# A routed expert layer in 59 blocks of 128 rows instead of 33 of 256

**Profiler page.** One profiled execution on the slowest core, in us unless ns is written; L12 is line 12 of the kernel. 1 busy time (PEld: TensorE's weight loads), 2 busy tenths in 40 slices (PEclk: granted clock), 3 DMA queues, 4 the chain that ended last, 5 costly groups with the idle time before them and its releaser, 6 DMA issues. The chain is left out here.

```text
span 2153.3 us, 35021 instructions
## 1 busy us (share of the span) xinstructions
PE 1714.5 (80%) x10639; PEld 1342.5 (62%) x10640; DVE 1363.4 (63%) x3407; ACT 1014.5 (47%) x1189; POOL 422.0 (20%) x451
## 2 busy tenths in 40 slices
PE   4489689989982788769999976992698897899485
PEld 2244455555551676659999975782455685898374
DVE  4644899999998433564666664455324545788455
ACT  2423799999993233343333323540432343655121
POOL 1000000000001342521233335662001001013234
PEclk9799899999996599879999997996898899999788
DMA  2887322222241135280000004552000000301142
GB/s 72 337 309 287 86 57 57 57 57 57 57 119 40 31 94 152 71 248 1 8 13 10 10 14 145 190 186 64 0 0 23 0 0 0 81 14 55 53 105 63
DMA packets 153298, 173.52 MB, mean 81 GB/s; under 512 B 72741, under 2 KB 134173, under 8 KB 149125
## 3 DMA queue, kind: packets, MB, share of 16 engines
q1 hardware_dynamic: 137629, 130.60, 20.2%
q0 software_dynamic: 15024, 39.55, 6.0%
q10 hardware_dynamic: 576, 2.52, 0.3%
HBM read 124.21 MB, written 50.17 MB: 81 GB/s over the span
## 5 line engine op out<-in xcount | busy, mean ns | idle before, releaser
L750 ACT ACTIVATE head_loop_step<-head_loop_scores,head_loop_turn_bigd 128x1664 fp8e4<-128x1664 f32 x240 | 380.0, 1670 | 0.1
L835 PE MATMUL psum<-head_loop_masked,head_loop_parts 128*102 128x512 fp8e4 (+1 forms) x1664 | 333.7, 356 | 52.4 <-DVE head_loop_masked L791 49.8
L835 PEld LDWEIGHTS psum<-head_loop_masked,head_loop_parts 128*102 128x102 bf16 x1664 | 189.3, 133 | 192.8 <-issue 99.7
L791 DVE TENSOR_TENSOR head_loop_masked<-head_loop_step,edge 128x416 uint32<-128x416 uint32 x416 | 226.5, 582 | 7.1 <-ACT head_loop_step L750 6.4
L1242 ACT ACTIVATE cosine_probs<-psum 128x512 f32<-128x512 f32 x169 | 100.9, 597 | 208.2 <-PE psum L1403 207.1
L810 DVE TENSOR_SCALAR head_loop_step<-head_loop_scores,head_loop_negd 128x1664 uint8<-128x1664 f32 x176 | 189.6, 1077 | 0.7 <-DVE head_loop_negd L772 0.7
L1426 PEld LDWEIGHTS psum<-g_x,cosine_masked 128*128 128x128 f32 x1352 | 174.2, 191 | 12.0 <-DVE cosine_masked L1276 3.3
L1426 PE MATMUL psum<-g_x,cosine_masked 128*128 128x129 f32 x1352 | 180.9, 276 | 0.1
L1403 PE MATMUL psum<-normed_t,g_qt 128*128 (+1 forms) x684 | 177.3, 383 | 3.7 <-DVEq L1269 3.7
L1276 DVE SCALAR_TENSOR_TENSOR cosine_masked<-edge,cosine_probs 128x512 f32<-128x512 f32 (+1 forms) x169 | 120.4, 712 | 81.3 <-ACT cosine_probs L1242 40.3
L1818 PE MATMUL psum<-g_hp,weighted_weights 128*128 128x129 f32 x1352 | 159.2, 278 | 7.4 <-DVE weighted_weights L1759 7.1
(11 more groups left out here) (446 smaller groups left out, 2939.2 us busy)
## 6 DMA issues: line engine op xcount, KB each, us to landing
normed<-in_adj SPq DMA_DIRECT2D x12, 1664.0 KB, 8.8
g_a<-in_adj SPq DMA_DIRECT2D x11, 1664.0 KB, 8.8
expert_slots<-zero SPq DMA_DIRECT2D x1, 14784.0 KB, 54.4
head_loop_scores<-head_scores SPq DMA_DIRECT2D x16, 832.0 KB, 4.7
head_loop_parts<-head_parts SPq DMA_DIRECT2D x16, 663.0 KB, 7.4
head_parts<-g_xall SPq DMA_DIRECT2D x1, 5304.0 KB, 20.1
edge<-in_adj SPq DMA_DIRECT2D x3, 1664.0 KB, 10.2
f1m_rows<-expert_slots SPq DMA_DIRECT2D x33, 132.0 KB, 3.1
```

The costliest lines, as they stand in the source:

```text
L750: nc.scalar.activation(ST[:, slot, :].bitcast(FP8), SB[:, q, :], ACT.Sigmoid, bias=BT[:, q, j:j + 1], scale=BIG, saturate=False).then_inc( ...
L791: nc.vector.tensor_tensor(ME[:, (T * q + j) % MRING, :].rearrange("p (t i) -> p t i", i=P).bitcast(U32), ST[:, slot, :].rearrange("p (t i) ...
L835: last = nc.tensor.matmul(K.PS[0:C, 4 * q + b, 0:n], XH[:, q, j, :], ME[:, slot, at:at + n].bitcast(FP8), start=(j == 0), stop=(j == T - 1))
```

**Old kernel.**

| | before |
|---|---|
| median of 3 runs | 2155.12 us (2149.96 to 2155.87) |
| profiled execution, its own time | 2155.15 us |
| its span in the trace | 2153.3 us |
| PE busy over the span | 1714.5 us (80%) |
| expert stage, first row load issued | at 1308.12 us |
| expert stage, 1350 to 1380 us: PE, ACT, POOL busy | 27.42, 16.23, 20.58 us of 30 |
| same stretch: granted clock, share of DMA engines, GB/s | 1.00, 0.62, 199 |

**Computes.**

```python
def _L1_ffn_ref(...):                      # the same thing in short form
    top_vals, top_idx = jax.lax.top_k(xn @ Wg + bg, 2)
    w = softmax(top_vals)                  # (rows, 2)
    for e in range(8):                     # D = 128, H = 512
        y_e = gelu(xn @ W1[e] + b1[e]) @ W2[e] + b2[e]
        y  += y_e * w_of_expert_e          # 0 unless e is one of the two
```

**Patch.** Blocks have 128 rows, and there are 59 of them; rings have four places. SyncE issues three transfers a block (rows, weights, second bias), each behind a value that it reads from a table into a register, and GpSimd only scatters. All loops are unrolled in Python. The two products take turns between two sets of PSUM banks, and the first product of b+1 and the transpose of b+2 stand ahead of the second product of b. A row carries five notes from which two VectorE operations and a copy form share and destination, and the buffer is filled beforehand with a number beyond every node in place of zeros. The diff, cut to its core (in the stage's queues only the new lines are shown):

```diff
-SPARSE_BLOCKS = 33
-SENT = P + 4
-SLOTS1 = 8 * REGION + 8 * PAIR_BLOCK
+SPARSE_BLOCKS = (2 * T * P + 8 * (P - 1)) // P
+SENT = P + 5
+SLOTS1 = 8 * REGION + 8 * P
...
-        self.KMAX = REGION // PAIR_BLOCK
+        self.KMAX = REGION // P
...
-        notes = self.SENT[:, bass.ds(2 * i, 2), P + 1:SENT]
+        notes = self.SENT[:, bass.ds(2 * i, 2), P:SENT]
         nc.vector.tensor_copy(notes[:, :, 0], self.FIRST[:, 0, :])
-        nc.vector.tensor_copy(notes[:, :, 1], self.DEN[:])
-        link(nc.vector.tensor_tensor(notes[:, :, 2], self.EXPD[:], self.DEN[:], ALU.mult), base)
+        nc.vector.tensor_copy(notes[:, :, 3], self.DEN[:])
+        link(nc.vector.scalar_tensor_tensor(notes[:, :, 1], self.EXPD[:], 1.0, self.DEN[:], ALU.subtract, ALU.mult), base)
...
-        BLOCK, NB = PAIR_BLOCK, SPARSE_BLOCKS
-        RING, A = 3, BLOCK // P
+        BLOCK, NB = P, SPARSE_BLOCKS
+        RING = 4
         H = HT * P
-        XE = sb("rows", [P, RING, A, SENT], F32)
+        XE = sb("rows", [P, RING, SENT], F32)
         XET = sb("rows_t", [P, RING, BLOCK], F32)
         WB = sb("w", [P, RING, 2 * H + HT], F32)
         B2 = sb("b2", [P, RING, P], F32)
         G = sb("hidden", [P, RING, HT, BLOCK], F32)
-        Y = sb("results", [P, RING, A, P], F32)
-        TO, S = sb("to", [P, RING, A], I32), sb("s", [P, 4, A], F32)
+        Y = sb("results", [P, RING, P], F32)
+        HERE, TO = sb("here", [P, RING, 2], F32), sb("to", [P, RING], I32)
         in_x, in_w = [sem(f"in_x{q}") for q in range(RING)], [sem(f"in_w{q}") for q in range(RING)]
-        in_b = [sem(f"in_b{q}") for q in range(RING)]
         transposed, xt_ready, hidden, active = sem("transposed"), sem("xt_ready"), sem("hidden"), sem("active")
         summed, y_ready, stored = sem("summed"), sem("y_ready"), [sem(f"stored{q}") for q in range(RING)]
-        held, dve = sem("held"), sem("dve")
+        dve = sem("dve")
         slots, results = D["slots1"], D["landing"]
-        TURNS = NB // RING
+        def hidden_at(b, h):
+            return K.PS[:, 2 + 2 * (b % 2) + h // 2, h % 2 * P:(h % 2 + 1) * P]
         with nc.Block() as block:
 
             @block.gpsimd
             def _(pool):
...
                 for b in range(NB):
...
+                    q = b % RING
+                    pool.wait_ge(y_ready, b + 1)
+                    nc.gpsimd.indirect_dma_start(out=results, out_offset=bass.IndirectOffsetOnAxis(ap=TO[:, q:q + 1], axis=0),
+                                                 in_=Y[:, q, :], in_offset=None, bounds_check=2 * NP - 1,
+                                                 oob_is_err=False).then_inc(stored[q], 16)
                 for q in range(RING):
...
+                    pool.wait_ge(stored[q], 16 * len(range(q, NB, RING)))
 
             @block.sync
             def _(sp):
...
+                def load(b):
+                    q = b % RING
+                    base = sp.value_load(BASE_ROW[0:1, b:b + 1], min_val=0, max_val=SLOTS1 - BLOCK)
+                    sp.dma_start(XE[:, q, :], slots[bass.ds(base, BLOCK), :]).then_inc(in_x[q], 16)
+                    row = sp.value_load(WROW[0:1, b:b + 1], min_val=0, max_val=7 * P)
+                    sp.dma_start(WB[:, q, :], D[f"{name}_w"][bass.ds(row, P), :]).then_inc(in_w[q], 16)
+                    expert = sp.value_load(EXPERT[0:1, b:b + 1], min_val=0, max_val=7)
                     sp.dma_start(B2[:, q, :], D[f"{name}_b2"][bass.ds(expert, 1), :].rearrange("a d -> (a d)")
...
+                                 .partition_broadcast(P)).then_inc(in_w[q], 16)
+                for b in range(NB):
+                    if b >= RING:
+                        sp.wait_ge(y_ready, b - RING + 1)
+                    load(b)
             @block.tensor
             def _(pe):
...
+                def turn(b):
+                    q = b % RING
+                    pe.wait_ge(in_x[q], 16 * (b // RING) + 16)
+                    if b:
+                        pe.wait_ge(xt_ready, b)
+                    nc.tensor.transpose(K.PS[:, 0, 0:P], XE[:, q, 0:P], K.IDENT[:]).then_inc(transposed, 1)
+                def up(b):
+                    q = b % RING
+                    pe.wait_ge(in_w[q], 32 * (b // RING) + 32)
                     pe.wait_ge(xt_ready, b + 1)
...
+                    if b >= 2:
+                        pe.wait_ge(active, HT * (b - 1))
                     for h in range(HT):
...
+                        nc.tensor.matmul(hidden_at(b, h), WB[:, q, h * P:(h + 1) * P], XET[:, q, :],
                                          start=True, stop=True).then_inc(hidden, 1)
 
...
+                def down(b):
+                    q = b % RING
                     pe.wait_ge(active, HT * b + HT)
...
+                    if b >= 2:
+                        pe.wait_ge(y_ready, b - 1)
+                    for h in range(HT):
+                        last = nc.tensor.matmul(K.PS[:, 6 + b % 2, 0:P], G[:, q, h, :], WB[:, q, H + h * P:H + (h + 1) * P],
+                                                start=(h == 0), stop=(h == HT - 1))
                     last.then_inc(summed, 1)
 
...
+                turn(0)
+                up(0)
+                turn(1)
+                for b in range(NB):
+                    if b + 1 < NB:
+                        up(b + 1)
+                    if b + 2 < NB:
+                        turn(b + 2)
+                    down(b)
 
             @block.scalar
             def _(act):
...
+                for b in range(NB):
+                    q = b % RING
+                    if b >= RING:
+                        act.wait_ge(summed, b - RING + 1)
+                    for h in range(HT):
+                        act.wait_ge(hidden, HT * b + h // 2 * 2 + 2)
+                        nc.scalar.activation(G[:, q, h, :], hidden_at(b, h), ACT.Gelu,
+                                             bias=WB[:, q, 2 * H + h:2 * H + h + 1]).then_inc(active, 1)
 
             @block.vector
             def _(v):
                 link = Link(v, dve)
...
+                def columns(b):
                     v.wait_ge(transposed, b + 1)
...
+                    if b >= RING:
+                        v.wait_ge(hidden, HT * (b - RING + 1))
+                    nc.vector.tensor_copy(XET[:, b % RING, :], K.PS[:, 0, 0:P]).then_inc(xt_ready, 1)
+                def notes(b):
+                    q = b % RING
+                    x = XE[:, q, P:SENT]
+                    if b >= RING:
+                        v.wait_ge(stored[q], 16 * (b // RING))
+                    link(nc.vector.scalar_tensor_tensor(HERE[:, q, :], x[:, 0:1].to_broadcast([P, 2]), EXPERT_F[:, b:b + 1], x[:, 1:3],
+                                                        ALU.not_equal, ALU.mult))
+                    link(nc.vector.tensor_tensor(HERE[:, q, :], HERE[:, q, :], x[:, 3:5], ALU.add))
+                    nc.vector.tensor_copy(TO[:, q:q + 1], HERE[:, q, 1:2])
+                def result(b):
+                    q = b % RING
+                    v.wait_ge(summed, b + 1)
+                    link(nc.vector.tensor_tensor(Y[:, q, :], K.PS[:, 6 + b % 2, 0:P], B2[:, q, :], ALU.add))
+                    nc.vector.tensor_scalar(Y[:, q, :], Y[:, q, :], HERE[:, q, 0:1], None, ALU.mult).then_inc(y_ready, 1)
+                columns(0)
+                columns(1)
+                for b in range(NB):
+                    if b + 2 < NB:
+                        columns(b + 2)
+                    notes(b)
+                    result(b)
 
 
```

More of the change, by code:

```diff
@@ L168, in _ @@
                 nc.gpsimd.memset(K.ZERO[:], 0.0).then_inc(consts, 1)
-                pool.wait_ge(consts, 7)
+                nc.gpsimd.memset(K.FAR[:], 2.0 * NP).then_inc(consts, 1)
+                pool.wait_ge(consts, 8)
                 nc.gpsimd.affine_select(out=K.IDENT[:], in_=K.IDENT[:], compare_op=ALU.not_equal, fill=1.0,
@@ L176, in _ @@
                 nc.gpsimd.memset(K.COMB[:], 0.0).then_inc(consts, 1)
-                pool.wait_ge(consts, 10)
+                pool.wait_ge(consts, 11)
                 for k in range(2):
@@ L183, in _ @@
                             pattern=[[-1, HC]], channel_multiplier=1).then_inc(consts, 1)
-                        pool.wait_ge(consts, 11 + 3 * k + s)
+                        pool.wait_ge(consts, 12 + 3 * k + s)
             @block.tensor
@@ L1059, in constants @@
     def constants(self, pool):
-        for dst, step, base, p in ((self.STEP, PAIR_BLOCK, 0, 0), (self.BI, 1, 0, 0), (self.PART, 1, 0, 1),
+        for dst, step, base, p in ((self.STEP, P, 0, 0), (self.BI, 1, 0, 0), (self.PART, 1, 0, 1),
                                    (self.BASE, REGION, -1, 0)):
@@ L1063, in constants @@
                                 allow_small_or_imprecise_dtypes=True).then_inc(self.consts, 1)
-        self.nc.gpsimd.iota(self.SENT[:, :, P], pattern=[[-P, T]], base=NP, channel_multiplier=-1,
+        self.nc.gpsimd.iota(self.SENT[:, :, P + 4], pattern=[[P, T]], base=0, channel_multiplier=1,
```

(89 more changed lines are left out.)

**Predicted.** SyncE's issues, three a block at 3.3 us, were to replace TensorE as the bound. 2155 us plus 52 for issues, 1 for tables, 4 for the round trip, minus 2 at the start, gave 2210 us, range 2187 to 2245.

**Outcome.** Run time went up by 2.5%.

The changed kernel takes 2207.79 us (2203.83 to 2212.22), the kernel before, on the same chip, 2155.49 us (2149.96 to 2156.35): ratio 1.0249, 95% interval 1.0221 to 1.0277, or 52 us more. The profiled execution has a span of 2208.3 us.

A forecast was written before the change was run, and what follows sets the result against it.

The forecast's parts named there:

- predicted bound of 3.3 us a block: SyncE in the stage: three transfers a block, issues 1.12 and 1.09 us apart, 3.3 us against TensorE's 2.2.
- 52 us for the issues: Expert stage: 59 blocks at SyncE's pace need 195 us where 33 blocks took 143, so 52 us more.
- the round trip: Ring of four: landing, products and signals, some 10 us over three periods, close to 3.3 each; about 4 us more.
- longer tables: Tables of blocks get longer with 59 blocks: 1 us more.
- 2 less at the start: Start of the stage: quicker without GpSimd's queue, 2 us less.
- TensorE at 2.2 us: TensorE with 128 rows: transpose and both products halve, about 2.2 us a block, 59 blocks 130 us.
- the padding to be won: TensorE's work in the stage: padding that falls away would be worth some 12 us.
- The way to a faster kernel that the forecast named: SyncE's unrolled register reads run ahead, issues 0.7 us apart or less, TensorE stays bound: 12 us won, 2143 us; faster 0.06.

**Why the prediction was right.**

**The main cause.** The forecast said that SyncE's issues would replace TensorE's products as what sets the pace, and they did. SyncE got three transfers a block, each behind a read of a value into a register, and can issue only one in 1.10 us. The predicted bound of 3.3 us a block was measured as 3.47 us, above the 2.0 us that TensorE needs where it waits for nothing. SyncE waited for a free place only 4.1 us in the stage, where it had waited 57.0 us before. From the first to the last load of rows it is 58 * 3.47 = 201 us where it had been 32 * 4.35 = 139 us: 62 us more, of which 52 us reached the end of the kernel. When one value read was left out (the second bias then came from row 0 for every block), the next transfer started 0.38 us after the one before in place of 1.10.

**But SyncE alone does not explain the 52 us.** Taking a third of its work away brought only 12 us without the read (2195.5 us) and 6 us with the weights on GpSimd (2202.1 us). Right behind stands the trip through the ring of four: a place is loaded, its block is worked out, and only its result lets SyncE load it again. With the weights on GpSimd SyncE waited for such a place in 54 of 55 loads, 71.4 us in all. Lengthening the ring alone was worth 4 us (2204.0 us; 5 us by the stage's period in the traces, and no more than runs of one kernel differ), since SyncE was too slow anyway. With the weights on GpSimd and rings of six together the kernel took 2164.2 us, ratio 1.0048 to the kernel before: four fifths of the loss are these two limits together, each hiding the other. What remains is 10 us. There GpSimd's two issues a block, with the 0.30 us before each, fill 2.58 us of the 2.68 us of a block, and the DMA engines are 91% busy with 59 fetches of 514 KB in place of 33; whether the latter adds to it was not isolated.

**The forecast of 2210 us and its sum.** Said: 52 us for the issues and 4 for the round trip, 1 for longer tables, 2 less at the start. The first two, 56 us, were measured as 62: the mean distance of two issues was 1.156 us and not 1.10, and of that excess of 10 us in all, waits for a free place are 4.1 us and longer issues (up to 0.94 us and not 0.34) 1.8 us. The other 4 us are mostly longer gaps, by 0.3 to 0.4 us, one of them every 24 us or so from 1320.8 us on; they stand in the kernel with rings of six as well, and their cause is open. The other two terms stand at 1 us less, as said: the first load went out at 1307.0 us and not 1308.1. That proves neither, as this start moved from 1304.7 to 1307.3 us, and once to 1313.0, in the kernels of the experiments, which all have the same code ahead of the stage. What nobody had counted is the stage's end: from the last load of rows to the last result it took 9.1 us where a block of 256 rows had taken 12.3, and from there to the next stage's first load 8.5 us and not 12.8 (the cause of this last part is open). 62 - 1 - 3 - 4 = 54 us, against 53 us by which the next stage starts later. That the total was met to 2 us is therefore luck: two terms were off against each other.

**The step that was off: the round trip.** The forecast let a place of the ring come round once in three periods, with the weights' landing of 4.2 us in it, 10 us in all. The trip that binds is that of the rows, because the transpose of block b+2 stands ahead of the second product of b: it spans two periods, and with the weights on GpSimd it took 6.1 us at its shorter and 2 * 3.44 = 6.9 us in the mean. The size of its effect on this kernel (4 us) was right, and its 3.3 us a block was near the 3.44 us measured, but its make-up was not: neither the number of periods nor the transfer in it. It matters as soon as SyncE is relieved, which by SyncE's issues alone would have won 40 us and more. Without the third value read it won 12, with the weights on GpSimd 6, and with the bias load on ScalarE the kernel lost 23 (19 of them in the stage).

**TensorE at 2.2 us, and the padding to be won.** The forecast took half of each duration of the block before. The durations did not quite halve: the first product's eight matmuls of half as many columns took 1.06 us and not half of 1.89, the single transpose 0.27 and not half of 0.38, 2.39 us in all. But durations overlap, and where TensorE waited for nothing a block took it 2.00 us in the changed kernel and 1.90 us in the one with the weights on GpSimd and rings of six. In the kernel before, the period of 4.34 us was not all work either: it holds a wait of 0.35 to 0.42 us for ScalarE, and TensorE was busy 118.78 of 130 us. So 2.2 us was too high and the 12 us to be won too low: by an estimate from these periods 59 * 1.90 = 112 us stand against 33 * 4.34 = 143 us, some 30 us, had TensorE stayed the bound. No run came there; the nearest took 2.68 us a block. The way to a faster kernel that the forecast named, register reads running ahead so that issues fall to 0.7 us, did not happen: the unrolled issues stood 1.10 us apart.

**Unrolling.** ScalarE's table load fell to one, from 11 times 1.28 us in the loop before. TensorE's second product had waited there for ScalarE 11.6 us in all, 0.6 us at the longest, so no more than that could be won by it; no run tried it alone.

**What to carry to other kernels.**

Before a load moves to another engine's queue, add up what that queue issues in a period at the distance of two issues in the trace (here 1.10 us with a value read, 0.38 without), not at the issue's own 0.34 us. Then count how many periods the trip of a ring really spans, by the order on the consuming engine: a transfer that is needed two steps ahead of the work that frees its place takes two places off the ring. Where two limits stand close together, lifting one shows little (12 and 4 us, or 6 and 4 us), and only both together (35 and 44 us) tell what each holds back. Halving the blocks nearly doubles how often each expert's weights are fetched (59 times for 33), whatever the padding saves.

**What the runs showed of the hardware.**

A transfer issued from SyncE with an address that was read from a table costs the queue 1.10 us, of which 0.34 are the issue; one with a fixed address started 0.38 us after the one before it. After a wait the read stays in the way: 0.73 us from the end of the result to the issue.

Moving one of three transfers from SyncE to ScalarE made the whole slower by 23 us, 19 of them in the stage: the weights landed after 5.2 us and not 3.5, at 62% busy DMA engines, with a granted clock of TensorE of 0.82 in the stage against 0.96. TensorE waited 57 us for weights there. The loads went out in bursts, mostly three blocks 2.2 to 3.0 us apart and then a wait; whether that alone makes the later landings is open.

TensorE's granted clock was 1.00, the level of 2.4 GHz, in the kernel before from 1320 to 1450 us, and 0.96 in the changed one from 1330 to 1500 us, so part of that time was spent at the lower level of 1.2 GHz. One such part is 1401.0 to 1404.4 us, with a granted clock of 0.52: TensorE had stood idle for 2.47 us up to 1399.76 us, and its products of eight matmuls then took 1.92 and 1.78 us in place of 1.06. The busy share does not order the kernels: TensorE was busy 66% at a clock of 0.96 in the changed one and 70% at 0.82 with the bias load on ScalarE.

The gather by GpSimd and the plain load by SyncE moved the same weights at about the same rate: with rings of six they reached 270 and 260 GB/s at 91% and 94% busy engines. From issue to landing the gather took longer, 8.0 us in the median against 4.3. The Trainium skill, "DMA: Bandwidth & Descriptors", section "Specifications", gives about 358 GB/s as the memory's limit for one core. The means of these two stretches stayed below it, but not every short slice did: in the kernel with the bias load on ScalarE the transfers moved 403 GB/s in one slice of 4.5 us. The measurement decides, so the figure is no ceiling for a short stretch here.
